# Gates and masks of two mixture-of-experts feed-forwards: rows read from DRAM in place of selector matmuls

**Profile.** The page is one execution under the profiler, slowest core; times in us unless marked ns, Lnnn a source line. Parts: engine busy times, 40 slices in busy tenths (PEclk is TensorE's granted clock), DMA queues, the critical chain, the costliest instruction groups (busy, mean ns, idle before and its releaser), DMA issues. The chain is left out here.

```text
span 1527.6 us, 22335 instructions
## 1 busy us (share of the span) xinstructions
PE 1258.2 (82%) x7696; PEld 582.4 (38%) x7696; DVE 1130.1 (74%) x1298; ACT 720.4 (47%) x1121; POOL 576.3 (38%) x405
## 2 busy tenths in 40 slices
PE   4937999999995769999996676878867867877998
PEld 2412333433333734454443212322322322356565
DVE  5768999999953544444445879999999999964544
ACT  2515999999995133333333783323333323303221
POOL 2320110101002203222334058998989988921000
PEclk9957999999997569999996887998999998985999
DMA  3321111111104200000001004333333323300000
GB/s 101 122 86 48 55 60 45 54 53 59 38 17 113 85 0 0 1 0 0 0 0 28 2 12 145 126 118 107 124 124 124 124 104 108 119 21 9 14 15 27
DMA packets 50302, 91.19 MB, mean 60 GB/s; under 512 B 9495, under 2 KB 25511, under 8 KB 50215
## 3 DMA queue, kind: packets, MB, share of 16 engines
q1 hardware_dynamic: 49710, 89.66, 18.2%
q10 hardware_dynamic: 504, 0.37, 0.1%
HBM read 76.25 MB, written 13.37 MB: 59 GB/s over the span
## 5 line engine op out<-in xcount | busy, mean ns | idle before, releaser
L618 DVE TENSOR_REDUCE att_found<-PS 128x2 f32<-128x1024 f32 (+2 forms) x288 | 333.1, 1218 | 10.8 <-PE PS L690 8.9
L1515 PE MATMUL PS<-ms_ch,ident_sb 128*128 128x512 f32 x512 | 277.6, 670 | 70.3 <-POOL ms_ch L1622 70.3
L666 ACT ACTIVATE att_prob<-PS 128x512 f32<-128x512 f32 x576 | 313.4, 596 | 28.3 <-PE PS L712 15.3
L1622 POOL TENSOR_TENSOR ms_ch<-xnT,ms_c_rows 128x1024 f32<-128x1024 f32 x128 | 302.8, 2378 | 49.2 <-PE PS L1515 26.7
L1580 DVE TENSOR_TENSOR_SCAN xnT<-ms_decay,PS 128x1024 f32<-128x1024 f32 x96 | 216.0, 2275 | 4.5 <-DVE PS L1567 0.5
L731 PE MATMUL PS<-att_prob,att_v 128*32 128x256 f32 (+1 forms) x2560 | 181.8, 370 | 3.0 <-ACT att_out L655 2.8
L1515 PEld LDWEIGHTS PS<-ms_ch,ident_sb 128*128 128x128 f32 x512 | 100.2, 207 | 196.2 <-POOL ms_ch L1622 105.5
L1553 ACT ACTIVATE PS<-m_dt,m_a 128x1024 f32<-128x1024 f32 x32 | 35.8, 1118 | 265.4 <-DVE xnT L1580 265.4
L1027 POOL TENSOR_TENSOR f_yT<-f_yT,f_prod 128x512 f32<-128x512 f32 x56 | 71.0, 1268 | 209.0 <-DVE f_prod L1082 209.0
L690 PE MATMUL PS<-kr,qr 55*128 55x128 bf16 (+4 forms) x1152 | 120.8, 290 | 29.7 <-PEq L256 16.0
L712 PE MATMUL PS<-qr,kr 55*128 55x128 bf16 (+4 forms) x1152 | 114.0, 275 | 14.8 <-ACT att_prob L666 8.2
(11 more groups left out here) (214 smaller groups left out, 1784.5 us busy)
## 6 DMA issues: line engine op xcount, KB each, us to landing
ms_c_rows<-bc_rows_dram SPq DMA_DIRECT2D x64, 512.0 KB, 5.6
ms_b_row<-bc_rows_dram SPq DMA_DIRECT2D x32, 512.0 KB, 3.8
qk_parts_dram<-qkv_parts SPq DMA_DIRECT2D x48, 128.0 KB, 1.8
heads_dram<-att_out SPq DMA_DIRECT2D x16, 256.0 KB, 2.4
...
```

Of the source, the lines that this page charges most:

```text
L618: dve.tensor_reduce(found[:, :, pair, first:first + (n - 1) * step + 1:step], PS[:, bank:bank + 2, :].rearrange("p r (w n) -> p r w n", w= ...
L666: act.activation(prob[:, step % PROB_RING * GH + h, :], PS[:, SCORE_BANK + unit % SCORE_RING, :], ACT.Exp, scale=float(D) ** -0.5).then_in ...
L1515: last = pe.matmul(PS[:, Y_BANK + 2 * half + q, :], g.ident[:, :], ch[:, half, q * CH:(q + 1) * CH], start=j == 0 and not odd, stop=j == J ...
L1622: pool.tensor_tensor(ch[:, half, :], h[:, odd, half, :], c_rows[:, s % C_RING, :], ALU.mult).then_inc(ch_ready, 1)
```

**Old kernel.**

- time, median of 3 runs (lowest to highest): 1527.36 us (1527.1 to 1528.5)
- time of the profiled execution, its span: 1529.38 us, 1527.6 us
- granted TensorE clock, mean: 0.898
- PE busy: 1258.2 us (82%)
- DVE busy: 1130.1 us (74%)
- ACT busy: 720.4 us (47%)
- POOL busy: 576.3 us (38%)
- DMA: 91.19 MB, mean 60 GB/s

**Task.**

```python
x = x + attention(layernorm(x))                       # L0_attn, B=4, T=1024, width 128
x = x + L0_ffn(layernorm(x))
x = x + mamba(layernorm(x))                           # L1_attn, 16 states
x = x + L1_ffn(layernorm(x))

def _L0_ffn_ref(x, gate_w, w1, b1, w2, b2, w3, b3, sw1, sw2, sw3):
    xt = x.reshape(-1, D)                             # 4096 tokens, D = H = 128, E = 8, K = 2
    scores = jax.nn.softmax(xt @ gate_w.T, axis=-1)
    top_vals, idx = jax.lax.top_k(scores, K)
    weights = jnp.take_along_axis(scores, idx, axis=1)
    xs = xt[:, None, :] * weights[:, :, None]
    y = jnp.zeros_like(xt)
    for e in range(E):
        mask = (idx == e).astype(x.dtype)
        h = jax.nn.silu(jnp.einsum('tkd,hd->tkh', xs, w1[e]) + b1[e])
        x2 = jnp.einsum('tkh,dh->tkd', h, w2[e]) + b2[e]
        x3 = jnp.einsum('tkd,hd->tkh', xs, w3[e]) + b3[e]
        y = y + jnp.sum(x2 * x3 * mask[:, :, None], axis=1)
    z = jax.nn.silu(xt @ sw1.T) * (xt @ sw2.T) @ sw3.T
    return y + z

def _L1_ffn_ref(x, gate_w, lb_bias, expert_gate_w, expert_up_w, expert_down_w, shared...):
    scores = jax.nn.sigmoid(xf @ gate_w.T + lb_bias)
    topw, topi = jax.lax.top_k(scores, K)
    topw = topw / (topw.sum(-1, keepdims=True) + 1e-08)
    for e in range(E):                                # expert width 64
        m = topi == e
        sel = m.any(axis=-1)
        wmean = (topw * m).sum() / jnp.maximum(m.sum(), 1)
        y = _mlp(xf, expert_gate_w[e], expert_up_w[e], expert_down_w[e])
        out = out + jnp.where(sel[:, None], y * wmean, 0)
    return out + _mlp(x, shared_gate_w, shared_up_w, shared_down_w)
```

**Patch.** The six-fold repeats and the three-part split go, and with them the selector matmuls (64 of gates and 32 of masks), the 64 matmuls of b3, and the preparation of b3 in parts on ScalarE and GpSimd in the stage ahead. The routing stages now turn gates (float32) and masks (bfloat16) with two transposes each and write them to DRAM. SyncE reads them back as rows spread over the partitions: for each chunk and expert of the first feed-forward one gate row (256 KB in SBUF) and one mask row (128 KB), each in a ring of four; for the second one, eight half-width mask rows per chunk, in two turns. In the first feed-forward the multiplication that makes xm moves from VectorE to GpSimd, which runs three experts ahead with a ring of four; adding b3 and masking moves from TensorE and ScalarE to one VectorE instruction, so that ScalarE keeps only silu. In the second, the product with the mask reads SBUF in place of PSUM. The semaphores of the rings are made once and counted on through the scan between the feed-forwards.

```diff
@@ -223,9 +223,13 @@
     g.PS = ctx.enter_context(nc.psum_tensor("PS", [P, 8, BANK], F32))
     g.stat_steps, g.rstd_ready, g.normed, g.transposed, g.stored = (
         ctx.enter_context(nc.semaphore(name)) for name in ("norm_steps", "rstd_ready", "normed", "transposed", "stored"))
+    g.ring_in = [ctx.enter_context(nc.semaphore(f"ring_in{r}")) for r in range(4)]
+    g.second_ring_in = [ctx.enter_context(nc.semaphore(f"second_ring_in{r}")) for r in range(4)]
     g.consts_loaded = ctx.enter_context(nc.semaphore("consts_loaded"))
     g.qk_parts = nc.dram_tensor("qk_parts_dram", [2, 3, NG, D, GH, T], BF16).ap()
     g.heads = nc.dram_tensor("heads_dram", [B * H, CPB, 2 * D, CH], F32).ap()
+    g.gate_rows = nc.dram_tensor("gate_rows_dram", [8, N], F32).ap()
+    g.mask_rows = nc.dram_tensor("mask_rows_dram", [2, 8, N], BF16).ap()
     g.inverses = nc.dram_tensor("inverses_dram", [B * H, 1, T], F32).ap()
     g.bc_rows = nc.dram_tensor("bc_rows_dram", [32, N], F32).ap()
     return g
@@ -756,10 +760,12 @@
                     values(NG - 1, v)
 
 NE = 8
-ROUTE_STEPS = 23
+ROUTE_STEPS = 19
 HID = 128
 NSH = 2
-GROWS = 9 * NE
+ROW_RING = 4
+XM_RING = 4
+XM_AHEAD = 3
 
...
@@ -823,33 +827,10 @@
 
         @block.scalar
         def _(act):
-            act.dma_start(b3[:, :], g.w["b3_rows"]).then_inc(b3_in, 16)
-            act.dma_start(part_of_row[:, :], g.w["part_of_row"]).then_inc(b3_in, 16)
             for dst, src in e.route.pairs:
                 act.dma_start(dst, src).then_inc(e.route.loaded, 16)
-            act.preload_act_table(ACT.Copy)
-            act.wait_ge(b3_in, 32)
-            act.activation(b3_part[:, 0, :], b3[:, :], ACT.Copy).then_inc(b3_rounded, 1)
-            act.wait_ge(b3_steps, 1)
-            act.activation(b3_part[:, 1, :], b3_rest[:, :], ACT.Copy).then_inc(b3_rounded, 1)
             act.wait_ge(inverted, 1)
             act.dma_start(g.inverses[EARLY:, :, :].rearrange("i a (k t) -> i (a k) t", k=CPB), inverse[:, :]).then_inc(inverse_out, 16)
-            act.wait_ge(b3_steps, 2)
-            for part in range(3):
...
@@ -906,10 +887,7 @@
     e.route.rank = e.route.tensor("rank", [P, NE], g.w["rank"])
     e.w1, e.w2, e.w3 = (e.tensor(n, [P, NE, P], g.w[n]) for n in ("w1", "w2", "w3"))
     e.sw1, e.sw2, e.sw3 = (e.tensor(n, [P, NSH, P], g.w[n]) for n in ("sw1", "sw2", "sw3"))
-    e.b1, e.b2 = (e.tensor(n, [P, NE], g.w[n]) for n in ("b1", "b2"))
-    e.sel = e.tensor("sel", [GROWS, NE, P], g.w["sel_gate"], BF16)
-    e.gT = ctx.enter_context(nc.sbuf_tensor("gT0", [GROWS, N], BF16))
-    e.b3_rows = ctx.enter_context(nc.sbuf_tensor("b3_rows_sb", [GROWS, NE, P], BF16))
+    e.b1, e.b2, e.b3 = (e.tensor(n, [P, NE], g.w[n]) for n in ("b1", "b2", "b3"))
     return e
 
 
@@ -920,30 +898,37 @@
         sem = lambda name: ctx.enter_context(nc.semaphore(f"r0_{name}"))
         xnT, PS = g.xnT, g.PS
         gate_w, rank = w.route.gate_w, w.route.rank
-        s, tmp, mask, gate = (sb(n, [P, NT, NE]) for n in ("s", "tmp", "mask", "gate"))
+        s, tmp, mask = (sb(n, [P, NT, NE]) for n in ("s", "tmp", "mask"))
         w1 = sb("w1", [P, NT])
-        by_token = sb("by_token", [P, NT, GROWS], BF16)
-        dve_steps, exp_done, turned, stored = map(sem, ("dve_steps", "exp_done", "turned", "stored"))
+        by_row = sb("by_row", [P, 2, NE, NT])
+        gates, masks = sb("gates", [P, 2, P]), sb("masks", [P, 2, P], BF16)
+        dve_steps, exp_done, turned, stored, written = map(sem, ("dve_steps", "exp_done", "turned", "stored", "written"))
         block = ctx.enter_context(nc.Block())
         SOFTMAX = 2
+
+        @block.sync
+        def _(sp):
+            sp.wait_ge(stored, 1)
+            sp.dma_start(by_rows(g.gate_rows), gates[:, :, :]).then_inc(written, 16)
+            sp.wait_ge(stored, 2)
+            sp.dma_start(by_rows(g.mask_rows[0, :, :]), masks[:, :, :]).then_inc(written, 16)
+            sp.wait_ge(written, 32)
 
         @block.tensor
         def _(pe):
             pe.wait_ge(dve_steps, ROUTE_STEPS)
-            for n in range(NT):
-                last = pe.transpose(turned_bank(PS, n, GROWS), by_token[:, n, :], g.identb[:, :])
-                if n % 8 == 7:
-                    last.then_inc(turned, 1)
+            for which in range(2):
+                turn_rows(pe, PS, by_row[:, which, :, :], g.ident, 1 + which).then_inc(turned, 1)
 
         @block.scalar
         def _(act):
             act.preload_act_table(ACT.Exp)
             act.wait_ge(dve_steps, SOFTMAX)
             act.activation(s[:, :, :], tmp[:, :, :], ACT.Exp).then_inc(exp_done, 1)
-            for q in range(NT // 8):
-                act.wait_ge(turned, q + 1)
-                act.activation(w.gT[0:GROWS, q * 8 * P:(q + 1) * 8 * P], PS[0:GROWS, 1 + q, :].bitcast(BF16), ACT.Copy).then_inc(stored, 1)
-            act.wait_ge(stored, NT // 8)
+            for which, rows in enumerate((gates, masks)):
+                act.wait_ge(turned, which + 1)
+                act.activation(rows[:, :, :].rearrange("p a t -> p (a t)"), PS[:, 1 + which, 0:2 * P], ACT.Copy).then_inc(stored, 1)
+            act.wait_ge(stored, 2)
 
         @block.vector
         def _(dve):
@@ -959,20 +944,22 @@
             steps.done(dve.reciprocal(w1[:, :], w1[:, :]))
             steps.done(dve.tensor_tensor(s[:, :, :], s[:, :, :], over(w1), ALU.mult))
             top_two(dve, steps, s, rank[:, :], tmp, w1, mask)
-            steps.done(dve.tensor_tensor(gate[:, :, :], s[:, :, :], mask[:, :, :], ALU.mult))
-            rows = lambda k: by_token[:, :, k * NE:(k + 1) * NE]
-            steps.done(dve.tensor_copy(rows(0), gate[:, :, :]))
-            steps.done(dve.tensor_tensor(gate[:, :, :], gate[:, :, :], rows(0), ALU.subtract))
-            steps.done(dve.tensor_copy(rows(1), gate[:, :, :]))
-            steps.done(dve.tensor_tensor(rows(2), gate[:, :, :], rows(1), ALU.subtract))
-            steps.done(dve.tensor_copy(by_token[:, :, 3 * NE:].rearrange("p n (k e) -> p n k e", e=NE),
-                                       mask[:, :, :].rearrange("p n (a e) -> p n a e", a=1).to_broadcast([P, NT, GROWS // NE - 3, NE])))
+            steps.mark(dve.tensor_tensor(by_row[:, 0, :, :].rearrange("p e n -> p n e"), s[:, :, :], mask[:, :, :], ALU.mult))
+            steps.done(dve.tensor_copy(by_row[:, 1, :, :].rearrange("p e n -> p n e"), mask[:, :, :]))
             assert steps.n == ROUTE_STEPS
 
 
-def turned_bank(PS, n, rows):
-
-    return PS[0:rows, 1 + n // 8, (n % 8) * P // 2:(n % 8 + 1) * P // 2].bitcast(BF16)
+def by_rows(dram):
+
+    return dram.rearrange("(f e) (n t) -> (e n) f t", f=2, t=P)
+
+
+def turn_rows(pe, PS, by_row, ident, bank):
+
+    half = NE // 2
+    for f in range(2):
+        last = pe.transpose(PS[:, bank, f * P:(f + 1) * P], by_row[:, f * half:(f + 1) * half, :].rearrange("p e n -> p (e n)"), ident[:, :])
+    return last
 
 
 def first_ffn(nc, g, w):
@@ -980,18 +967,21 @@
     with ExitStack() as ctx:
         sb = lambda name, shape, dt=F32: ctx.enter_context(nc.sbuf_tensor(f"f0_{name}", shape, dt))
         sem = lambda name: ctx.enter_context(nc.semaphore(f"f0_{name}"))
-        X, xnT, PS, gT, b3_rows = g.X, g.xnT, g.PS, w.gT, w.b3_rows
-        w1, w2, w3, b1, b2, sw1, sw2, sw3, sel = w.w1, w.w2, w.w3, w.b1, w.b2, w.sw1, w.sw2, w.sw3, w.sel
+        X, xnT, PS = g.X, g.xnT, g.PS
+        w1, w2, w3, b1, b2, b3, sw1, sw2, sw3 = w.w1, w.w2, w.w3, w.b1, w.b2, w.b3, w.sw1, w.sw2, w.sw3
         loaded, loads = w.loaded, w.all
-        xm, h, x3s, prod = (sb(n, [P, 2, CH]) for n in ("xm", "h", "x3s", "prod"))
+        h, x3s, prod = (sb(n, [P, 2, CH]) for n in ("h", "x3s", "prod"))
+        xm = sb("xm", [P, XM_RING, CH])
+        gate_row, mask_row = sb("gate_row", [P, ROW_RING, CH]), sb("mask_row", [P, ROW_RING, CH], BF16)
         yT = sb("yT", [P, 2, CH])
...
@@ -1016,21 +1006,48 @@
                 return shared, NSH * c + s
             return expert, 1 + NE * c + s - 2
 
+        def row_turn(c, e):
+
+            return 16 * (NE // ROW_RING * c + e // ROW_RING + 1)
+
+        @block.sync
+        def _(sp):
+            for c in range(NCH):
+                for e in range(NE):
+                    q, r, tokens = NE * c + e, e % ROW_RING, slice(c * CH, (c + 1) * CH)
+                    if q >= ROW_RING:
+                        sp.wait_ge(xm_ready, q - ROW_RING + 1)
+                    sp.dma_start(gate_row[:, r, :], g.gate_rows[e:e + 1, tokens].to_broadcast([P, CH])).then_inc(gate_in[r], 16)
+                    if q >= ROW_RING:
+                        sp.wait_ge(x3_stored, 1 + q - ROW_RING + 1)
+                    sp.dma_start(mask_row[:, r, :], g.mask_rows[0, e:e + 1, tokens].to_broadcast([P, CH])).then_inc(mask_in[r], 16)
+
         @block.gpsimd
         def _(pool):
             pool.sem_inc(summed, 1)
 
-            def chunk(c, k):
-                for e in range(1, NE):
-                    pool.wait_ge(summed, (NE - 1) * c + e)
```

(170 more changed lines are left out.)

22 lines of the change are left out of this document (3 added, 19 removed).

**Estimate beforehand.** The prediction took TensorE to bound both feed-forwards. Gains of 28 us (first), 7 us (second), 1 us (first routing) and nothing for b3's preparation summed to 36 us, giving 1491.4 us; it predicted 1492 us, range 1486 to 1506.

**After the run.** Faster: a run takes 2.7% less time than it did.

The kernel after takes 1485.44 us (median of 4 runs, 1483.77 to 1486.84), the one before 1527.23 us in the same rounds: ratio 0.9725, 95% interval 0.9708 to 0.9742. The profiled execution has a span of 1482.0 us, the shortest of the four.

A forecast was written before the change was run, and what follows sets the result against it.

The forecast's parts named there:

- The direction: Whole kernel: faster, with chance 0.93, against 0.03 for the same and 0.04 for slower.
- main cause: Both feed-forwards: TensorE bounds them, so dropped matmuls come off the end, 0.22 us for each bfloat16 one of 512 columns.
- First feed-forward: First feed-forward: 64 gate and 64 bias matmuls dropped, 128 x 0.22 = 28 us gained.
- The forecast's way to a slower kernel: First feed-forward: rows come too slowly, 269 us in place of 242, whole about 1546 us; little weight, slower at 0.04.
- GpSimd keeps up: First feed-forward: GpSimd's 15 operations a chunk take 19 us against about 26.5 us of TensorE; tight within a chunk.
- Routing: Ahead of the first feed-forward: casts and evictions (3.75 us) go, DRAM write, read and a multiplication come; 1 us gained.
- Preparation of b3: Beside the attention output: dropping the preparation gives nothing, because it lay beside that stage.
- Second feed-forward: Second feed-forward: 32 mask matmuls dropped, 7 us gained.
- Other stages: Outside the feed-forwards and first routing: no gain in the sum; nothing counted in the second routing.

**Why the forecast fell short.**

The forecast was 1492 us, 36 us from four terms, in a range of 1486 to 1506 us. The kernel took 1485.44 us. The direction and the main cause were right. The terms were 28 us for the first feed-forward, 7 for the second, 1 for the routing and none for the rest; the feed-forwards gave somewhat less, and what lies outside them, given 1 us, gave some 10 to 16 by the table.

**Main cause: right.** TensorE bounds both feed-forwards, and the dropped bfloat16 matmuls, each 0.22 us of its time, come off the end. With 160 unread matmuls put back where they had been, the kernel after took 1518.8 us in place of 1485.4, ratio to the kernel before 0.9963 in place of 0.9725. That is 33 of the 42 us by these two medians (36 by the ratios to the kernel before, which was timed anew beside each), with ScalarE and VectorE still as the change left them.

**First feed-forward: forecast 28 us, measured 24.4 us (249.1 to 224.7).** The price of one matmul was right: a steady chunk takes 27.0 us in place of 30.6, and seven of them gave 25.0 us. What is missing lies in the first chunk, which took 28.2 us in place of 27.6 though it had 3.5 us less of matmuls. There the rows from DRAM came 3 us apart, at 125 GB/s, while TensorE could have used one every 2.6 us. It would have shown more had the granted clock not reached its upper level 3.0 us behind the start of the stage, against 5.8 us before; 2.8 us less at half clock are worth some 1.4 us, an estimate from these two traces. The forecast's way to a slower kernel, rows that come too slowly, was thus real, but for one chunk of eight: later the DMA engines are 35 to 43% busy and GpSimd waits for no row. With 60 of the 64 mask rows left out, and with them SyncE's waits for VectorE ahead of those loads, the waits of GpSimd ended after the fifth expert in place of the eighth, and the stage was 1.5 us shorter. Why this first burst moved only 125 GB/s stays open; right after it, between 571 and 576 us, the same rows came at 271 GB/s.

**GpSimd keeps up: right.** It works 18.2 of 26.5 us, each operation at 1.27 us, and TensorE has no gap in the steady stretches. The VectorE operations beside it read one operand from PSUM, and the new one takes 0.75 us, as the old product did.

**Routing: forecast 1 us, measured 4.4 us (46.3 to 41.9).** The term was mis-sized. The last VectorE operation ahead of the transposes ends at 541.4 us in place of 546.7, of which 3.1 us came from earlier stages and 2.2 us from the casts and splits. Four transposes and two evictions of 0.38 us take the place of 32 and four of 1.02 us. The write to DRAM takes back some 1.8 us: ScalarE's table load, the first thing of the next stage, comes 2.2 us behind the last eviction in place of 0.4. The first feed-forward also no longer starts with a matmul that spreads gates. The kernel after:

```profile
541.05 0.37 DVE L948 COPY r_by_row<-r_mask 128x256 f32<-128x256 f32 x1
541.47 1.12 PE L961 MATMUL PS<-ident_sb,r_by_row 128*128 128x128 f32 x4 [10.01 <-DVE r_by_row L948]
...
542.62 0.38 ACT L930 ACTIVATE r_masks<-PS 128x256 bf16<-128x256 f32 x1
...
545.20 1.28 ACT L1050 ACT_TABLE_LOAD   x1 [2.19 <-PEq L896]
...
546.08 2.04 PE L1147 MATMUL PS<-xnT,e_w_sw 128*128 128x512 f32 x2 [3.50 <-PEq L1125]
```

**Preparation of b3: forecast nothing, measured 2.9 us.** This step failed. The forecast said that the preparation lay beside the attention output and so was free. It lay beside it in time, but it slowed two of VectorE's eight multiplications of two operands in SBUF, on which the matmuls of the stage wait: the first took 1.98 us beside a GpSimd subtraction of 2.12 us, the fifth 2.29 us beside a GpSimd addition of 2.11 us, both with two operands in SBUF as well, where 0.69 us is usual. With the preparation put back the stage took 32.9 us again, and the two multiplications 1.89 and 2.38 us; with its loads and ScalarE operations but without GpSimd's it took 30.3 us, and both multiplications 0.69 us, against 30.0 us without any. In two more profiles of the kernel before the stage took 34.1 and 34.6 us, so 2.9 us is at the low end of what the preparation costs. The Trainium skill says in GPSIMD Engine Reference, section Specifications, that GpSimd's SBUF interfaces are shared with VectorE, with contention when a VectorE instruction has two SBUF inputs; the 1.98 and 2.29 us here agree, and so do the additions and multiplications of the first feed-forward, where VectorE has a PSUM operand and neither engine slows.

**Second feed-forward: forecast 7 us, measured 5.4 us by the two profiles (107.2 to 101.8).** The size of the term was right, and the pair of profiles is not like with like: the clock rose later after than before. The stage starts at 1408.9 us before and at 1368.9 after; the first two stretches are before, 2 to 6 us behind the start, the others after, 4 to 8 us behind it:

```profile
1410.90:1412.90 2.00, 2.00 (x5) 0.77 (x4) 0.26 (x1) 0.60 (x1) 0.00 (x0) 0.65 0.00 0
1412.90:1414.90 2.00, 2.00 (x7) 0.92 (x6) 0.96 (x2) 0.60 (x1) 0.00 (x0) 1.00 0.00 0
```

```profile
1372.90:1374.90 2.00, 2.00 (x3) 0.68 (x2) 0.56 (x1) 0.48 (x1) 0.00 (x0) 0.50 0.92 84
1374.90:1376.90 2.00, 2.00 (x6) 0.91 (x5) 1.09 (x2) 0.46 (x2) 0.00 (x0) 0.95 0.72 143
```

The granted clock goes from its lower level (0.50, 1.2 GHz) to its upper one (1.00, 2.4 GHz), with TensorE busy all the time in both. Read from the means of these stretches, it rose 3.4 us behind the start before and 6.2 us after; half of the 2.8 us between them, 1.4 us, is most of the missing 1.6. The other profiles bear this out: the two more of the kernel before took 108.4 and 108.3 us with the clock up at 5.6 us, and of three variants of the kernel after two took 100.5 and 100.1 us with the clock up at 2.8 us and one 101.8 us with it up at 6.2 us. With 32 unread matmuls put back in this stage it took 107.0 us with the clock up at 2.8 us as well, 6.9 us more than the variant of 100.1 us.

**Other stages: forecast nothing, measured 3 to 8 us.** The scan took 417.7, 414.9 and 414.9 us in three profiles of the kernel before and 412.1 to 413.0 us in five of the kernel after and its variants, so the change shortens it by 2 us or more, and the first profile shows 5.6. Its instructions are the same. The first profile had the lowest granted clock over the scan, 0.91, against 0.94 in the other two of the kernel before, which goes with its 2.8 us more. The rest isn't the clock, which is 0.93 to 0.95 after; it shows as GpSimd's waits for TensorE, 22 us in those two profiles and 16 to 19 us after, and what shortens them stays open. The stretch ahead of it went from 122.4 to between 119.7 and 121.0 us. One microsecond of that is seen: before, GpSimd's first product of the scan began with a VectorE product of two SBUF operands and its pair took 2.82 us; after, it began 0.33 us ahead of it, and the pair took 1.81 us. The first matmul of the scan waits for this pair. GpSimd's first product took 1.49 us in all three profiles of the kernel before and 0.40 us in all five of the others. Before, and then after:

```profile
916.00 2.82 POOL L1613 TENSOR_TENSOR ms_diag<-ident_sb,m_w_d 128x128 f32<-128x128 f32 x2 [0.57 <-POOLq L1214]
916.01 2.56 DVE L1562 TENSOR_TENSOR ms_dtu<-m_dt,m_u 128x1024 f32<-128x1024 f32 x2 [2.78 <-PEq L1214]
```

```profile
882.84 1.81 POOL L1616 TENSOR_TENSOR ms_diag<-ident_sb,m_w_d 128x128 f32<-128x128 f32 x2 [0.55 <-POOLq L1216]
883.17 2.56 DVE L1565 TENSOR_TENSOR ms_dtu<-m_dt,m_u 128x1024 f32<-128x1024 f32 x2 [3.08 <-DVEq L1216]
```

The sum of the stages by the two profiles is 45.6 us, more than the 42 us of the medians: the profiled execution of the kernel after was the fastest of its four, and the one of before had the longest scan.

**The range** was too narrow on the fast side. It allowed for one kind of error, stalls that take gain back, and for none that add to it.
